# Two expert layers: slot tables from one-hot products, the residual from adding scatters, the second bias inside the experts' sums

## What was changed

The DRAM table is gone. For every pick VectorE writes a one-hot of the lane (125 x 10 x 128) and a one-hot of the tile times the token's number, the gate's upper part and the gate's lower part (125 x 10 x 3 x columns). TensorE multiplies the two over the tokens, and VectorE makes the three columns from the result. The first residual is stored straight into the second layer's output array, and GpSimd adds the attention's result to it with ten scatters. The second bias, split into two fp16 rows, is added by one more product into every output sum of an expert. The bias is loaded and split between the first two graph layers.

```diff
 # GpSimd, move_rows: no record scatters; ahead of move_rows("m1"):
-                for c in range(PICKS[tag]):
-                    for m in range(NT):
-                        pool.indirect_dma_start(table_dram[tag][:, :],
-                                                bass.IndirectOffsetOnAxis(ap=token_addr[:TP, c, m:m + 1], axis=0),
-                                                records[:TP, c, m, :], None).then_inc(sem(f"{tag}_records_out"), 16)
...
             power("n5", rstd)
+            pool.wait_ge(sem("x3_out"), 2 * PARTS)
+            for m in range(NT):
+                pool.indirect_dma_start(moe_dram["m1"][:, :], bass.IndirectOffsetOnAxis(ap=token_row[:TP, m:m + 1], axis=0),
+                                        acc[:TP, m, 0:D], None, compute_op=ALU.add).then_inc(sem("base_out"), 16)
             move_rows("m1")
...
 # ScalarE
             relational(0)
+            for c in (0, 32):
+                act.dma_start(b2_raw[c:c + EXPERTS, :], a["b2x"]).then_inc(sem("b2_in"), 16)
...
-                act.dma_start(table[:, 0:TABLE_COLS[tag], :], table_dram[tag].rearrange("(p t) f -> p t f", p=128)
-                              ).then_inc(sem(f"{tag}_table_in"), 16)
...
-                    spread(act, node_view(x3_dram[0:5 * TP, :]), lambda lo, hi: acc[lo:hi, 0:5, 0:D], "x3_out")
+                    spread(act, node_view(moe_dram["m1"][0:5 * TP, :]), lambda lo, hi: acc[lo:hi, 0:5, 0:D], "x3_out")
...
 # VectorE
             relational(0)
+            dve.tensor_scalar(token_row[:TP, :], token1[:TP, :], -1.0, None, ALU.add)
+            then(dve.memset(b2_parts[:, :], 0.0))
+            then(dve.memset(b2_pick[:, :, :], 0.0))
+            dve.wait_ge(sem("b2_in"), 32)
+            for c in (0, 32):
+                p = slice(c, c + EXPERTS)
+                dve.tensor_copy(b2_pick[p, :, :], ident[p, p].rearrange("p (x o) -> p x o", o=1
+                                                                         ).to_broadcast([EXPERTS, EXPERTS, 128]))
+                ins = dve.tensor_copy(b2_parts[p, :], b2_raw[p, :])
+            then(ins)
+            p = slice(32, 32 + EXPERTS)
+            dve.tensor_tensor(b2_parts[p, :], b2_raw[p, :], b2_parts[p, :], ALU.subtract).then_inc(sem("b2_split"), 1)
...
 # VectorE, slots(tag)
-                    then(dve.tensor_copy(token_addr_f[:TP, c, :], lane))
...
-                    dve.tensor_copy(col(2), share[:TP, 0 if tag == "m0" else 2 + c, :])
+                    dve.tensor_copy(token_tile[:TP, c, :], tile)
+                    then(dve.tensor_copy(token_lane[:TP, c, :], lane))
+                    then(dve.tensor_tensor(in_tile[:TP, :, 0:cols_], rows(lanes[:TP, 0:cols_], cols_),
+                                           wide(token_tile[:TP, c, :], cols_), ALU.is_equal))
+                    for f, v in enumerate((token1[:TP, :], share[:TP, 0 if tag == "m0" else 2 + c, :], share_lo[:TP, c, :])):
+                        dve.tensor_tensor(tile_values[:TP, c, :, f, 0:cols_], in_tile[:TP, :, 0:cols_], wide(v, cols_), ALU.mult)
+                    signal(dve.tensor_tensor(in_lane[:TP, c, :, :], rows(lanes[:TP, :], 128),
+                                             wide(token_lane[:TP, c, :], 128), ALU.is_equal),
+                           "placed", PICKS["m0"] * (nth(tag) - 1) + c + 1)
+
+            def slot_rows(tag):
+
+                cols_ = TABLE_COLS[tag]
+                found, gate, low = (ps[:, 3, 32 * f:32 * f + cols_] for f in range(3))
+                dve.wait_ge(sem("tabled"), nth(tag))
+                dve.tensor_scalar(gather_row[:, 0:cols_], found, -1.0, 0.0, ALU.add, ALU.max)
+                dve.tensor_copy(slot_gate[:, 0:cols_], gate)
+                then(dve.scalar_tensor_tensor(no_token[:, 0:cols_], found, 0.0, pad_row[:, 0:cols_], ALU.is_equal, ALU.mult))
+                dve.tensor_tensor(slot_gate[:, 0:cols_], slot_gate[:, 0:cols_], low, ALU.add)
+                then(dve.scalar_tensor_tensor(scatter_row[:, 0:cols_], found, -1.0, no_token[:, 0:cols_], ALU.add, ALU.add))
+                dve.nop().then_inc(sem(f"{tag}_table"), 1)
...
             slots("m0")
+            slot_rows("m0")
             split_low("m0", 0, range(6))
...
-            for m in range(NT):
-                dve.tensor_scalar(gates[:TP, m, :], eye8[:TP, :], top_idx_f[:TP, m, 0:1], share[:TP, 2, m:m + 1],
-                                  ALU.is_equal, ALU.mult)
...
             slots("m1")
+            slot_rows("m1")
             split_low("m1", 0, range(6))
-            for m in range(NT):
-                dve.wait_ge(sem(f"last_in{m % 2}"), PARTS * (m // 2 + 1))
-                dve.tensor_tensor(acc[:TP, m, 0:D], acc[:TP, m, 0:D], again[:TP, m % 2, :], ALU.add
-                                  ).then_inc(sem("last_sum"), 1)
-            for m in range(NT):
-                dve.wait_ge(sem("last_sum"), m + 1)
-                for c in range(2):
-                    dve.wait_ge(sem("gb_full"), 2 * m + c + 1)
-                    av = acc[:TP, m, 384 * c:384 * (c + 1)]
-                    dve.tensor_tensor(av, ps[:TP, c + 4 * (m % 2), 0:384], av, ALU.add).then_inc(sem("gb_free"), 1)
             experts("m1")
...
 # TensorE
+            def table(tag):
+
+                cols_ = TABLE_COLS[tag]
+                for c in range(PICKS[tag]):
+                    pe.wait_ge(sem("placed"), PICKS["m0"] * (nth(tag) - 1) + c + 1)
+                    for m in range(NT):
+                        ins = pe.matmul(ps[:, 3, 0:96].rearrange("p (f t) -> p f t", f=3)[:, :, 0:cols_],
+                                        in_lane[:TP, c, m, :], tile_values[:TP, c, m, :, 0:cols_],
+                                        start=(c == 0 and m == 0), stop=(c == PICKS[tag] - 1 and m == NT - 1))
+                ins.then_inc(sem("tabled"), 1)
...
                         for c in range(2):
+                            if tag == "m1":
+                                pe.matmul(ps[:, 4 + c, 0:384], b2_pick[:, x, :], b2_parts[:, 384 * c:384 * (c + 1)],
+                                          start=True, stop=False)
                             for k in range(KH):
...
             for s in range(1, NT):
+                if s == 5:
+                    table("m0")
                 edge_sums(s)
...
             ranks("m1")
-            pe.wait_ge(sem("gates_ready"), 1)
...
-                    pe.matmul(ps[:TP, c + 4 * (m % 2), 0:384], gate_t[:, m * TP:(m + 1) * TP], b2_rows[:, 384 * c:384 * (c + 1)],
-                              start=True, stop=True).then_inc(sem("gb_full"), 1)
-            pe.wait_ge(sem("gb_free"), 2 * NT)
+            table("m1")
+            pe.wait_ge(sem("b2_split"), 1)
             experts("m1")
```

More of the change, by code:

```diff
@@ L84, in build @@
         minus_half = sb("minus_half", [128, NT])
-        gates = sb("gates", [128, NT, EXPERTS])
-        token = sb("token", [128, NT])
+        token1 = sb("token1", [128, NT])
+        token_row = sb("token_row", [128, NT], U32)
+        lanes = sb("lanes", [128, 128], F16)
+        pad_row = sb("pad_row", [128, TABLE_COLS["m1"]])
         ident16 = sb("ident16", [128, 128], F16)
@@ L126, in build @@
         token_slot_i = sb("token_slot_i", [128, 3, 2, NT], I32, mt)
-        token_addr_f = sb("token_addr_f", [128, 2, NT], F32, mt)
-        token_addr = sb("token_addr", [128, 2, NT], U32, mt)
-        records = sb("records", [128, 2, NT, 4], F32, mt)
+        token_lane = sb("token_lane", [128, 2, NT], F16, mt)
+        token_tile = sb("token_tile", [128, 2, NT], F16, mt)
+        share_hi = sb("share_hi", [128, 2, NT], F16, mt)
+        share_lo = sb("share_lo", [128, 2, NT], F32, mt)
+        in_lane = sb("in_lane", [128, 2, NT, 128], F16, mt)
+        in_tile = sb("in_tile", [128, NT, TABLE_COLS["m1"]], F16, mt)
+        tile_values = sb("tile_values", [128, 2, NT, 3, TABLE_COLS["m1"]], F16, mt)
         expert_tiles_f = sb("expert_tiles_f", [128, EXPERTS], F32, mt)
@@ L134, in build @@
         expert_slot0 = sb("expert_slot0", [128, EXPERTS], F32, mt)
-        table = sb("table", [128, TABLE_COLS["m1"], 4], F32, mt)
+        no_token = sb("no_token", [128, TABLE_COLS["m1"]], F32, mt)
         gather_row = sb("gather_row", [128, TABLE_COLS["m1"]], U32, mt)
@@ L158, in build @@
         edge = ExitStack()
-        pad_records = [sb(f"pad_records{i}", [128, cols, 4], F32, edge) for i, cols in enumerate(TABLE_COLS.values())]
         lane_f = sb("lane_f", [128, EJ], F32, edge)
@@ L200, in build @@
         adj_all = sb("adj", [128, NBUCKET * N + 4], F16, y)
+        b2_parts = sb("b2_parts", [40, D], F16, y)
+        b2_pick = sb("b2_pick", [40, EXPERTS, 128], F16, y)
         adj = adj_all[:, 0:NBUCKET * N].rearrange("p (b n) -> p b n", n=N)
+        b2 = ExitStack()
+        b2_raw = sb("b2_raw", [40, D], F32, b2)
+        b2.close()
         x_half = sb("x_half", [128, 2, 384], F32, y)
@@ L209, in build @@
         w2_first.close()
-        again = sb("again", [128, 2, D], F32, e0)
         ln_w = sb("ln_w", [128, D], F32, e0)
```

(74 more changed lines are left out.)

## What the kernel has to compute

```python
x = x + gnn(layernorm(x), ...)            # three relational graph layers, 1250 nodes x 768
x = x + ffn(layernorm(x)[None], ...)[0]   # first expert layer: 8 experts, each token goes to one
x = x + gcn(layernorm(x), ...)
x = x + vit_block(layernorm(x)[None])[0]  # attention, then the second expert layer

# first expert layer
e_idx = argmax(softmax(x @ router_w))
out += p[:, None] * (relu(x @ Wi_e) @ Wo_e)          # for the expert chosen
# second expert layer, top 2 of 8
top_vals, top_idx = top_k(xn2 @ w_gate, 2)
gates = softmax(top_vals)
acc += g[:, None] * (gelu(xn2 @ w1 + bb1) @ w2 + bb2) # for each of the two experts
```

## Baseline

| | |
|---|---|
| time, median of 3 (lowest to highest) | 3550.08 us (3541.33 to 3550.34) |
| the profiled execution: time / span | 3547.02 / 3545.2 us |
| granted TensorE clock, mean | 0.913 |
| busy: TensorE matmul / VectorE / ScalarE / GpSimd | 3055.6 / 1827.8 / 825.7 / 367.7 us |
| first expert product of the first / second expert layer starts at | 2034.86 / 3291.97 us |
| step between two products of 128x384 in the second layer | 0.16 us |
| adding scatter of 128 rows, median from issue to landing | 5.5 us |

### Profiler output for the unedited kernel

One profiled execution on the slowest core, in us unless ns is written; L12 is line 12 of the kernel. 1 busy time (PEld: TensorE's weight loads), 2 busy tenths in 40 slices (PEclk: granted clock), 3 DMA queues, 4 the chain that ended last, 5 costly groups with the idle time before them and its releaser, 6 DMA issues. The chain is left out here.

```text
span 3545.2 us, 64139 instructions
## 1 busy us (share of the span) xinstructions
PE 3055.6 (86%) x22154; PEld 2260.9 (64%) x22155; DVE 1827.8 (52%) x4362; ACT 825.7 (23%) x1588; POOL 367.7 (10%) x225
## 2 busy tenths in 40 slices
PE   5999997889999999999997684997878887865786
PEld 4655554457788888888886463574765576553664
DVE  7777767751121111221313454566787878786342
ACT  1011101110010000110001342112653465431453
POOL 0000010000001110011100221221000000002222
PEclk8999999999999999999998697998988898875898
DMA  4111212011200000001101265110000000013675
GB/s 94 48 42 57 67 57 67 1 26 51 55 16 16 31 29 14 18 27 31 44 5 35 77 200 168 54 53 23 1 14 14 14 1 14 14 31 104 178 194 124
DMA packets 80080, 186.73 MB, mean 53 GB/s; under 512 B 9602, under 2 KB 51901, under 8 KB 76856
## 3 DMA queue, kind: packets, MB, share of 16 engines
q1 hardware_dynamic: 55186, 100.69, 9.1%
q10 hardware_dynamic: 14846, 48.45, 4.9%
q0 software_dynamic: 9888, 35.49, 4.3%
HBM read 138.31 MB, written 50.10 MB: 53 GB/s over the span
## 5 line engine op out<-in xcount | busy, mean ns | idle before, releaser
L1672 PE MATMUL ps<-whi,hT_hi 128*125 128x384 f16 (+1 forms) x1700 | 569.2, 335 | 10.2 <-DVE v_parts L1485 5.1
L1673 PE MATMUL ps<-wlo,hT_hi 128*125 128x384 f16 (+1 forms) x1700 | 568.6, 334 | 0.0
L1674 PE MATMUL ps<-whi,hT_lo 128*125 128x384 f16 (+1 forms) x1700 | 568.5, 334 | 0.0
L1822 PE MATMUL ps<-y_hi,adj 125*125 125x384 f16 (+1 forms) x1400 | 463.3, 332 | 0.0
L1823 PE MATMUL ps<-y_lo,adj 125*125 125x384 f16 (+1 forms) x1400 | 463.2, 332 | 0.0
L1207 DVE SCALAR_TENSOR_TENSOR acc<-ps,inv_cnt,acc 125x384 f32 (+1 forms) x170 | 109.0, 641 | 472.8 <-PE ps L1823 472.8
L1672 PEld LDWEIGHTS ps<-whi,hT_hi 128*125 (+1 forms) x1700 | 232.8, 137 | 72.2 <-issue 9.1
L1673 PEld LDWEIGHTS ps<-wlo,hT_hi 128*125 (+1 forms) x1700 | 233.0, 137 | 58.0 <-issue 0.2
L1674 PEld LDWEIGHTS ps<-whi,hT_lo 128*125 (+1 forms) x1700 | 232.6, 137 | 58.0
L505 POOL CAST whi<-wraw 128x2304 f16<-128x2304 f32 (+3 forms) x31 | 56.3, 1816 | 2016.5 <-PE ps L1674 1466.3
L1193 DVE TENSOR_TENSOR y_lo<-ps,y_hi 125x384 f32 x120 | 66.9, 558 | 317.2 <-ACT y_hi L671 317.2
(11 more groups left out here) (338 smaller groups left out, 6462.0 us busy)
## 6 DMA issues: line engine op xcount, KB each, us to landing
wraw<-in_rel SPq DMA_DIRECT2D x12, 1344.0 KB, 6.2
wraw<-in_wi SPq DMA_DIRECT2D x8, 1152.0 KB, 5.6
w_raw_first<-in_wo SPq DMA_DIRECT2D x8, 1152.0 KB
wraw<-in_w SPq DMA_DIRECT2D x8, 1152.0 KB, 5.9
w_raw<-in_w SPq DMA_DIRECT2D x8, 1152.0 KB
wraw<-in_rel SPq DMA_DIRECT2D x6, 1152.0 KB, 5.5
early_products<-early_hi ACTq DMA_DIRECT2D x6, 980.0 KB
early_products<-early_lo ACTq DMA_DIRECT2D x6, 980.0 KB
```

Of the source, the lines that this page charges most:

```text
L1672: pe.matmul(p, xh, wh, start=first, stop=False)
L1673: pe.matmul(p, xh, wl, start=False, stop=False)
L1674: return pe.matmul(p, xl, wh, start=False, stop=last)
L1822: pe.matmul(ps[:TP, 2 + u, 0:Oc], x, ys_hi[:TP, s, 0:Oc], start=(s == 0), stop=False)
```

## A guess before measuring

TensorE's idle wait for the slot table was taken to bound the start of both expert layers, then TensorE's products the tiles. Terms: -52 - 14 + 8 + 5 = -53 us, so 3497 from 3550 us, range 3476 to 3518.

## Measured

The edit saved 1.0% of the run time.

The changed kernel takes 3507.55 us (median of three, 3507.2 to 3513.62); the ratio to the kernel before is 0.9896, 95% interval 0.9882 to 0.9910. That is 42.5 us less; 53 had been forecast. The span of the profiled execution falls by 39.8 us, from 3545.2 to 3505.4, and TensorE's mean granted clock rises from 0.913 to 0.923.

A forecast was written before the change was run, and what follows sets the result against it.

The forecast's parts named there:

- main step: Ahead of the second expert layer: without record scatters, reload and sums, the first expert product starts 52 us earlier, at 3239.6.
- the 4 us that the prediction allowed: Second expert layer: the row gather's landing, put at 4 us, between its issue near 3232.5 and the transposes.
- The widest new operation of VectorE: Second expert layer's table: largest of five wide operations per pick, 1280 elements a row, 1.4 us estimated from 0.9 for 768.
- The first expert layer: Gather out near 2008, second weight's split still last: first product from 2034.9 to about 2020.5, 14 us earlier.
- The bias preparation: Between the first two graph layers: splitting the bias on VectorE while TensorE waits costs 5 us.
- the residual scatters: Ten adding scatters on GpSimd from about 3163, while it has nothing else to do: counted as nothing.
- strongest way to a slower kernel: Adding scatters hold up packed row stores and normalization by more than 66 us: 3565 us; chance of slower 0.03.
- the bias products: On TensorE's path in the expert tiles: two a tile, 0.16 us each, some 25 tiles, cost 8 us.

## Looking back

### Why the prediction was right in direction and in its main step, and 10 us too hopeful

**Main cause: two preparations that ran side by side ahead of the second expert layer were both removed.** Before, the slot table went to DRAM and back by twenty record scatters (last one issued until 3261.6 us; the load back went out at 3262.9 and took 1.9), while VectorE added the reloaded residual and the bias product (until 3278.0) and TensorE made those products in fp32. VectorE copied the gather's rows out of the table only behind the last sum:

```profile
3277.44 0.56 DVE L1630 TENSOR_TENSOR acc<-ps,acc 125x384 f32<-125x384 f32 x1 [0.65 <-PE ps L2155]
3277.92 0.17 DVE L1337 CAST gather_row<-table 128x28 uint32<-128x28 f32 x1
```

The experts' first product waited for whichever ended last and came 83.2 us after the logits. With only the tables changed it came after 78.7 us, with only the residual and bias changed in the second layer after 57.9, with both after 30.4. Singly the parts are worth 4.4 and 25.3 us in this stretch, together 52.8: 23 us appear only when the second chain goes too. In whole time each part alone, although both runs kept the first layer's new table, gave 0.3% or less (3534.7 and 3536.8 us, beside 3545.3 for the kernel before), the two together 1.0%. The prediction put this step at 52 us. It had told the two chains as one sequence, first the record scatters and then the sums; since the change removes both, the size did not suffer from that. Six of the 52.8 us lie behind the gather: its first tile reached TensorE 4.1 us after the gather went out instead of 10.2, near the 4 us that the prediction allowed. The widest new operation of VectorE, estimated at 1.4 us, took 1.49; 0.9 us for 768 elements, scaled to 1280, would have given 1.5.

**The first expert layer was sized right.** Its gather went out earlier, but the split of the second weight still ended last: from logits to first product it took 30.3 us instead of 44.7, so 14.4 less, and 14 had been forecast.

**The bias preparation came out right partly by luck.** It was put at 5 us between the first two graph layers, and the time up to the first layer's logits grew by 4.5. But from the last sum of the first graph layer to the first sum of the next it took 11.81 us instead of 5.77, and 5.78 again in the run that keeps the old bias. So the preparation cost 6.0 us. VectorE does eight small operations from 1003.5 to 1008.1 us, and the next layer's operand waits behind them, which gives 4.4; then TensorE's clock, granted at 0.50 for 3.3 us behind its idle time, gives 1.7, a part that the prediction lacked. What hid it is that the first graph layer ended 2.0 us earlier than before, and 1.15 to 1.8 us earlier in four variants of the changed kernel; why is open.

**The step that failed: the residual scatters were counted as free.** The ten scatters that add the attention's result to the residual were put at zero because GpSimd was idle when they run. GpSimd is indeed idle, but the DMA engines are not. The stretch from the first normalized tile to the logits grew from 46.0 to 56.3 us, the share of the DMA engines' time from 0.29 to 0.73; the stores of the packed rows came late, and VectorE lost 8.5 us behind a full ring of three buffers. Another 1.4 us went to three VectorE operations that took 1.13 instead of 0.67 us while GpSimd issued. With the scatters left out the stretch took 45.96 us again. The prediction's strongest way to a slower kernel had named just this collision, at more than 66 us; it was real, at 10. The Trainium skill, "DMA: Bandwidth & Descriptors", in the section on SWDGE, HWDGE and iDMA, says that GpSimd's transfers and those that SyncE and ScalarE issue feed different queues inside the same DMA engines, which take them in turn. This trace agrees as far as it goes: in the stretch GpSimd's queue took 46% of the DMA engines' time and the queue of the stores 26%, and the stores slowed while the scatters ran; that the engines took turns is not visible in it.

**The term that was mis-sized: the bias products.** Two per tile were put at one step of 0.16 us each, 8 us in all. They cost 0.63 us per tile, 16 us over 26 tiles, because a product of 40 rows between products of 128 rows is started 0.1 us late, and so is the product behind it. The stretch as a whole grew by 14.9 us, so about 1.5 us came back elsewhere in it; where is open. With the operands padded to 128 rows both gaps vanished, the interval between two tiles fell from 8.02 to 7.70 us and the kernel took 3498.9 us, against an estimated 3508 with 40 rows on the same chip. So the 0.16 us were right for a product of the neighbours' shape, and wrong for this one. The Trainium skill, "TensorEngine Tiling (Array Packing)", key properties of the tiling modes, says that changing the tiling mode drains TensorE; it lists modes of 128, 64 and 32 rows. The gaps of 0.1 us on both sides of the 40-row product, and their absence at 128 rows, agree with that; that the 40-row product runs in another mode is shown by no run.

Adding the two misses, 10.4 and 6.9 us, to the forecast of -53 and taking off the unforeseen 2.4 us before the normalization gives -38; the span shows -39.8, the medians -42.5. The 2.4 us are no more than executions differ by: from the first product of the first expert layer to that normalization four variants of the changed kernel took 1124.8 to 1128.0 us, with no edit that bears on it.

### What to carry to other kernels

When two preparations end near each other ahead of a stage, taking one away gains about the distance to the other and what else goes with it: look for the second chain before you price the first, and price the removal of both by itself. Here the table was back 13 us ahead of the last sum. Without the sums this stretch got 25.3 us shorter, 15.0 because the rows were copied sooner, 4.2 for building the gates and 6.1 for a gather that landed sooner; without the record table it got only 4.4 us shorter. A longer wait of TensorE can cost more than its length: look at the granted clock behind it. Work moved to an idle engine's queue isn't free if it moves data: look at which transfers run in the same stretch, and how many buffers stand between them and the engine that sets the pace. A small product placed among full ones is better padded with zeros to their number of rows, where the array has them anyway.

### What the runs showed of the hardware that was not expected

The gap isn't a matter of fewer than 128 rows as such. In the attention of the kernel before, products with 96 rows stand between products with 128, and all start at the same step of 0.11 us. TensorE's timeline there:

```profile
3110.84 0.27 PE L2097 MATMUL ps<-q_a,k_a 128*125 x1
3110.95 0.27 PE L2099 MATMUL ps<-q_b,k_b 96*125 x1
3111.05 0.27 PE L2097 MATMUL ps<-q_a,k_a 128*125 x1
3111.16 0.27 PE L2099 MATMUL ps<-q_b,k_b 96*125 x1
```

With 40 rows between products of 128 rows it cost 0.1 us on either side. Where between 40 and 96 rows this changes wasn't tried.

The slowed VectorE operations follow a pattern that the scatters' issues on GpSimd set. One pair of rows after the change, GpSimd's and VectorE's:

```profile
3161.34 2.00 POOL L573 DMA_INDIRECT moe_m<-acc,token_row  x1 [0.30 <-issue]
3161.86 1.12 DVE L998 TENSOR_SCALAR stage<-acc,meanvar,rstd 125x768 f32<-125x768 f32 x1
```

In the three traces that have these scatters, all nine executions of this operation that began 0.52 to 0.75 us behind the start of an issue ended 1.64 to 1.66 us behind it, and the ones that began 1.5 us behind it took 0.69 to 0.70 us, hardly more than the usual 0.67. An operation with two tiles as inputs that began 0.54 us behind such a start took its usual 0.96 us. Why the one form waits and the other does not is not shown.
